# One fp32 pair of a DLRM interaction layer becomes a split pair with its low part made by an accumulating transfer

**Trace summary.** How to read it: one execution, slowest core, us unless ns; L and a number is a source line. 1 busy time by engine, 2 the same in 40 slices (tenths; PEclk the granted TensorE clock), 3 DMA queues, 4 the chain that set the end, 5 groups by cost and what they waited for, 6 DMA issues and landing times.

```text
span 1073.2 us, 15852 instructions
## 1 busy us (share of the span) xinstructions
PE 1042.0 (97%) x3325; PEld 629.6 (59%) x3325; DVE 839.9 (78%) x813; ACT 806.3 (75%) x2642; POOL 886.3 (83%) x514
## 2 busy tenths in 40 slices
PE   3799999999999999999999999999999999999998
PEld 2355566566566556656656656655665665665564
DVE  3688788788788878878878877887887887888660
ACT  2577877787787787778778778778877877877862
POOL 4298988988988888898898898889889889887772
PEclk8899999999999999999999999999999999999999
DMA  6988888888888888888888888888888888888620
GB/s 203 407 280 290 299 257 273 308 251 272 297 278 255 289 288 268 272 305 259 265 304 258 271 290 286 258 284 303 251 275 308 253 269 296 277 260 277 192 56 0
DMA packets 89425, 283.92 MB, mean 265 GB/s; under 512 B 12401, under 2 KB 29553, under 8 KB 64706
## 3 DMA queue, kind: packets, MB, share of 16 engines
q1 hardware_dynamic: 84354, 279.52, 78.5%
q0 software_dynamic: 4096, 4.20, 1.5%
q10 hardware_dynamic: 960, 0.03, 0.1%
HBM read 241.77 MB, written 8.39 MB: 233 GB/s over the span
## 4 chain that ended last, share of the span: by engine, by line
PE 94%; DMA 3%; POOL 1%; ACT 1%; DVE 1%; issue 0%; SPq 0%; POOLq 0%
PE out L537 41%; PE out L527 30%; PE out L510 20%; PE out L516 1%; POOL z_lo L294 1%; DMA hid<-hid 1%; DMA s<-x_dram 1%; PE f L564 1%; DMA emb<-in_tables,idx 0%; POOL emb L276 0%; DVE z1x L470 0%; ACT junk L354 0%; DMA idx<-in_ids 0%; DMA x_dram<-emb 0%; PE out L560 0%
## 5 line engine op out<-in xcount | busy, mean ns | idle before, releaser
L294 POOL TENSOR_TENSOR z_lo<-z,z_hi 128x1024 fp32r<-128x1024 f32 x320 | 753.7, 2384 | 129.1 <-ACT z_hi L362 128.0
L470 DVE TENSOR_TENSOR z<-s,f 128x1024 f32<-128x1024 f32 x320 | 372.6, 1214 | 1.9
L362 ACT ACTIVATE z_hi<-z 128x1024 fp32r<-128x1024 f32 x320 | 326.7, 1069 | 47.7 <-DVE z L470 40.2
L527 PE MATMUL out<-z1x,w1x 128*128 128x512 f32 x768 | 341.8, 595 | 3.1 <-DVE z1x L470 3.1
L470 DVE TENSOR_TENSOR z1x<-s,f 128x1024 f32<-128x1024 f32 x192 | 226.8, 1218 | 79.0 <-ACT f L337 71.9
L537 PE MATMUL out<-z_hi,w_hi 128*128 128x512 f32 x640 | 255.1, 399 | 3.9 <-POOL z_lo L294 3.9
L527 PEld LDWEIGHTS out<-z1x,w1x 128*128 128x128 f32 x768 | 146.4, 191 | 187.4 <-issue 187.0
L537 PE MATMUL out<-z_lo,w_hi 128*128 128x512 f32 x640 | 253.7, 396 | 0.0
L537 PE MATMUL out<-z_hi,w_lo 128*128 128x512 f32 x640 | 253.5, 396 | 0.0
L510 PE MATMUL out<-z,w0x 128*128 128x512 f32 x512 | 234.4, 601 | 10.3 <-DVE z L446 10.3
L446 DVE TENSOR_TENSOR z<-s,f 128x1024 f32<-128x1024 f32 x128 | 156.0, 1221 | 110.2 <-PE out L510 100.8
(11 more groups left out here) (63 smaller groups left out, 299.1 us busy)
## 6 DMA issues: line engine op xcount, KB each, us to landing
s<-x_dram SPq DMA_DIRECT2D x192, 1024.0 KB, 8.7
hid<-hid SPq DMA_DIRECT2D x128, 256.0 KB
x<-x_dram SPq DMA_DIRECT2D x64, 256.0 KB, 4.0
s<-x_dram SPq DMA_DIRECT2D x64, 256.0 KB, 7.1
x_dram<-emb SPq DMA_DIRECT2D x64, 128.0 KB
emb<-in_tables,idx_now POOLq DMA_INDIRECT x120, 6.3
z<-in_L_rec_W SPq DMA_DIRECT2D x1, 1024.0 KB, 6.9
z<-in_L_rec_W SPq DMA_DIRECT2D x1, 512.0 KB, 4.2
```

Source lines behind the costliest of these rows:

```text
L294: nc.gpsimd.tensor_tensor(z1_lo[:, k, :, :], z1[:, k, :, :], z1_hi[:, k, :, :].bitcast(F32), ALU.subtract).then_inc(lo1_done, 1)
L362: nc.scalar.activation(z1_hi[:, k, :, :], z1[:, k, :, :], ACT.Copy).then_inc(hi1_done, 1)
L470: nc.vector.tensor_tensor(dst, s1[:, mt % 2, j, :].unsqueeze(1).broadcast_to([P, 2, N]), f1[:, :, :], ALU.mult).then_inc(mult1_done, 1)
L527: last = nc.tensor.matmul(out1[:, model % 2, :], w1x[:, j, h, :], z1x[:, j, h, :], start=(j == 0 and h == 0), stop=False)
```

**Starting point.**

| | before |
|---|---|
| median of 3 runs | 1075.78 us (1075.38 to 1078.65) |
| the profiled execution's own time, and its span | 1075.02 us, 1073.2 us |
| TensorE matmul busy | 1042.0 us (97%) |
| VectorE busy | 839.9 us (78%) |
| ScalarE busy | 806.3 us (75%) |
| Pool busy | 886.3 us (83%) |
| chain that ended last | PE 94%, DMA 3% |
| mean granted TensorE clock | 0.99 |

**Computes.**

```python
def _cin_layer(h, x0, W, b):
    z = jnp.einsum('bhd,bmd->bhmd', h, x0).reshape(bsz, H * M, d)
    out = jnp.einsum('bcd,oc->bod', z, W) + b[None, :, None]
    return jax.nn.relu(out)
out0 = _cin_layer(inputs, inputs, W0, b0)          # 32 x 32 -> 128
next_hidden, direct0 = out0[:, :64, :], out0[:, 64:, :]
direct1 = _cin_layer(next_hidden, inputs, W1, b1)  # 64 x 32 -> 128
result = jnp.sum(jnp.concatenate([direct0, direct1], axis=1), axis=-1)
# result and dense_ctx then pass an MLP of 208 -> 512 -> 256 -> 1
```

**Modification.** The number of exact pairs goes from three to two, so six are split. The low part of split pair 1 is no longer subtracted by Pool: ScalarE writes the product negated and rounded to fp32r into the low tile, then the high tile as before, and Pool issues a transfer that adds the fp32 product to the low tile. Pool still subtracts the low parts of the five other split pairs. ScalarE's order of highs around its sums changes with the count.

```diff
-NE = 3
+NE = 2
 NS = C1 - NE
+ADDED = 1
+POOLED = [k for k in range(NS) if k != ADDED]
+NP = len(POOLED)
...
+                def add(k):
+                    pool.dma_start(z1_lo[:, k, :, :].bitcast(F32), z1[:, k, :, :], accum_op=ALU.add).then_inc(added, 16)
...
                 if model >= LAG:
-                    for k in range(1, NS):
+                    low(ADDED + 1)
+                    add(ADDED)
+                    for k in range(ADDED + 2, NS):
                         low(k)
...
+                if k == ADDED:
+                    nc.scalar.activation(z1_lo[:, k, :, :], z1[:, k, :, :], ACT.Copy, scale=-1.0)
                 nc.scalar.activation(z1_hi[:, k, :, :], z1[:, k, :, :], ACT.Copy).then_inc(hi1_done, 1)
...
                     high(t, mt, 1)
                     high(t, mt, 2)
+                    high(t, mt, 3)
                 if mt >= 1:
                     sums1(t - 1, mt - 1)
                 if mt >= 0:
-                    high(t, mt, 3)
                     high(t, mt, 4)
+                    high(t, mt, 5)
...
                     elif mt > 0:
-                        dve.wait_ge(lo1_done, NS * (t - 1) + j - NE + 1)
+                        if j - NE == ADDED:
+                            dve.wait_ge(added, 16 * t)
+                        else:
+                            dve.wait_ge(lo1_done, NP * (t - 1) + POOLED.index(j - NE) + 1)
...
                 for k in range(NS):
-                    pe.wait_ge(lo1_done, NS * t + k + 1)
+                    if k == ADDED:
+                        pe.wait_ge(added, 16 * (t + 1))
+                    else:
+                        pe.wait_ge(lo1_done, NP * t + POOLED.index(k) + 1)
```

More of the change, by code:

```diff
@@ L153, in dlrm_tower @@
         lo1_done = sem("lo1_done")
+        added = sem("added")
         prod0_done = sem("prod0_done")
```

**Outcome.** Run time went up by 17.1%.

The changed kernel takes 1261.3 us (median of 4 runs, 1259.14 to 1262.29) against 1075.58 us before: a ratio of 1.1714, 95% interval 1.1695 to 1.1732. It is 17% slower, 185.7 us.

The account below looks back on a forecast made before the run. TensorE, busy 97% of the span, was taken as the bound. A step of 15.5 us plus 0.8 for the late landing gives 16.3, 0.5 over before, some 30 us less a little at the ends: 1100 us, range 1054 to 1160.

Parts of the forecast that it names:

- the wait that decides: TensorE at split pair 1: the low part, added by Pool's transfer, was expected to land after TensorE wants it.
- The length of the landing: Pool's 512 KB accumulating transfer: 6.5 to 8 us expected, 7.1 used, from a 32 KB gather's 6.3; 1.6 us late.
- ScalarE's slack: ScalarE, each step: about 2.7 us of slack, so two more copies of 1.0 us fit.
- TensorE saves 0.32 us per tile: TensorE's pairs: exact 1.72 us, split 1.40 us; saves 20 us over 64 tiles, step 15.8 to 15.5 us.
- Pool's slack of 1.5 us: Pool, each step: five subtractions of 2.34 us stay; issuing the transfer takes about 1 us of the slack.
- The DMA engines need 14.9 to 16.5 us per step: DMA engines: 512 KB adds 1.6 us per step counted once, 3.2 twice; near or past the new limit.
- TensorE leaves 5.5 us: Split pair 1: transfer issued at S + 11.4, wanted at S + 16.9, S being TensorE's first split pass.
- A landing late by x costs x/2 per step: TensorE's wait for the transfer: 1.6 us late adds 0.8 us per step, as the next step's copies start from the same S.
- The strongest way to the other side: Transfer lands within 5.5 us, nothing waits, TensorE's saving stands: 1056 us; faster by over 0.3% had chance 0.27.

**Why the prediction was wrong.**

The forecast was 1100 us (1054 to 1160), slower; the kernel takes 1261.3 us. The direction was right, and so was the wait that decides. The length of the landing, which the sum rests on, was not, and the clock was left out of the sum; a third step, ScalarE's slack, was wrong too but hardly shows in this kernel's time. The main cause of the outcome: the low part of split pair 1 comes 10.1 us after Pool begins to issue its transfer, where TensorE's order leaves 5.5 us, so TensorE stands still in every second step and then begins again at half clock. With the same transfer made but awaited neither by TensorE nor by VectorE the kernel took 1118.6 us, so this is 143 of the 186 us.

- **TensorE saves 0.32 us per tile, a step of 15.5 us.** Right. In the changed kernel the steps in which nothing is late take 15.51 us (from 606.43 to 621.94).
- **ScalarE has 2.7 us of slack per step, so two more copies fit.** Wrong. I read a wait of ScalarE for TensorE (2.88 us) as free time. It lay inside a ring, from ScalarE's factor through VectorE's products back to ScalarE's highs, that had no spare time in a step of 15.8 us. Two copies more and one product less made it 16.42 us. With the waits for the landing out of the way, this alone held the kernel at 1118.6 us, 43 us over before; with the negated copy left out as well it took 1090.0 us, while half a subtraction less on Pool changed nothing (1117.5 us).
- **Pool's slack of 1.5 us takes the issue of 1 us.** It held in the main: the issue shows as 0.96 us and delays Pool's next subtraction by 0.64. Pool became a limit only when ScalarE had been relieved, at 15.9 us per step, with one short instruction of the experiment's own among its work.
- **The DMA engines need 14.9 to 16.5 us per step.** It held: they are busy 0.85 of the 18.6 us of the mean step, 15.8 us. Whether this alone would keep a step of 15.5 us away was not tried.
- **TensorE leaves 5.5 us from the start of the issue.** Right: 618.42 to 623.97, 5.55 us.
- **The landing takes 7.1 us, so it is 1.6 us late.** This is the step that failed most. It was 10.1 us with the issue (median 9.2 from issue to landing), 4.5 us late. I had scaled from a gather's 6.3 us and added little for bytes and accumulation. Cut to 64 KB the transfer landed after 5.8 us; as a plain copy of 512 KB after 8.3 us; adding keeps the engines busy twice as long as copying, 2.7 us against 1.3. By the forecast's own rule the measured landing gives 15.5 + 4.5 / 2 = 17.8 us per step, 2.0 over before, which would be an estimate of about 1195 us: past the range even without the clock. The Trainium skill ("DMA: Bandwidth & Descriptors", the section "Anatomy of one DMA") fits 2.0 us plus bytes / 436e3 for a transfer that Pool issues, which would be an estimate of 3.2 us for 512 KB. Under this kernel's load none of the 64 landed in less than 4.6 us, and the measurement decides.
- **A landing late by x costs x/2 per step.** The rule held, in a form I had not pictured: not x/2 in each step, but x in every second one. The late step moves the moment at which TensorE wants the next pair 1 by 22.0 us (623.97 to 646.00), but the next issue only by 18.9 us (618.42 to 637.28), so that one has 8.7 us and is in time.
- **Left out: the clock.** TensorE ran at a granted clock of 1.00 before the wait; in the first 3.5 us after the idle 4.4 us it was 0.50, and passes started 0.43 us apart in place of 0.23, the pace of 1.2 GHz, not of 2.4. This took 22.26 − 15.51 − 4.37 = 2.4 us in the step shown, whose mean clock is 0.85; 11 of the 29 late steps show about 0.92 and lose less, and one 1.00. Over the run TensorE's busy time is 1087.1 us for 3453 matmuls; where no transfer was awaited it was 1041.2 us for the same 3453, so 46 us of the 186 are clock. The Trainium skill ("TensorE: Matmul & The Clock Gate", Part 1) says that an idle array is put back to half rate. In the step shown the trace agrees, with 1.00 before the wait and 0.50 after it.

The forecast's step of 16.3 us was 15.5 and 0.8 for the late landing. The 60 steps with both layers take 18.6 us in the mean, for 15.8 before: TensorE is idle 2.1 us of it (124.9 us in all), and busy 16.5 us for work of 15.5 us, mostly by the clock. These steps account for 167 us of the 184 by which the span grew. The other 17 us lie at the ends: the first step with both layers takes 30.9 us for 21.9, with TensorE's longest wait for the transfer in it, 12.8 us, and what follows the last step takes 59.9 us for 52.7. The ring of 16.42 us is no further term: the stalled steps give it time to catch up, and it shows only when the stall is gone.

The strongest way to the other side that I named, a landing within 5.5 us with TensorE's saving kept, would not have given 1056 us either: with neither TensorE nor VectorE waiting for the landing the kernel is at 1118.6 us.

**What to carry to other kernels.**

Before an engine's idle time is counted as room, find the ring that it lies in: follow the work from one instruction of that engine through the others to the same instruction a step later. That way always takes one step; look whether some of it is spare, or whether each engine on it starts as soon as the one before it has delivered. ScalarE, busy 75% of the span, was on a ring without spare time. A transfer put into a chain of engines must be priced by its landing time in the loaded kernel, with the issue added, against the moment at which it is wanted; and where TensorE is what waits, the wait can be paid again in the clock after it. Issuing the transfer right after Pool's first subtraction, ahead of the gathers, gave 129 of 186 us back with all work kept (1132.65 us), but the gathers that then followed it landed in 10.3 us in place of 6.4.

**What the runs showed of the hardware.**

- Where the 512 KB transfer was issued just ahead of two gathers and during the large loads of the other queue, all three landed later: 11.2 us in place of 9.2, 10.3 in place of 6.4, 10.7 in place of 8.2. The load alone does not do it: with the old order, the same bytes and the DMA engines busy 0.96 of the time in both, they landed after 8.4, 6.0 and 8.6 us. Which of the three slows which was not separated.
- The landing of an accumulating transfer hardly follows its bytes here: 5.8 us for 64 KB, 9.2 us for 512 KB.
- The clock fell after nearly all waits of about 4 us in every second step (0.925 over the run), and mostly stayed up at waits of about a microsecond (0.985 over the run with the 64 KB transfer, where TensorE waited 47 times, 52.9 us in all). Between them the length of the wait does not decide alone. With the plain copy, waits of up to 2.7 us left 1.00 in nearly all steps, but one of 1.80 and one of 2.64 us were followed by passes 0.43 us apart; in the changed kernel one of 3.66 us left 1.00.
